# Edge stages of a graph block: loops over groups written out with constant group numbers

## The edit

Every loop of an edge stage on the five engines becomes a loop of the program that writes the kernel, so that each group has instructions of its own with constant numbers. `plain`, a wait on a semaphore that is always set, and the empty instruction ahead of each gather are taken out.

```diff
-        def plain(eng):
-            eng.wait_ge(s_on, 1)
...
         @block.sync
...
                 sp.wait_ge(s["scores"], g + 1)
-                plain(sp)
...
-            with sp.Fori(2, NG // 2) as i:
+            for i in range(2, NG // 2):
                 for q in range(2):
                     step(2 * i + q, q, i)
...
                     pool.wait_ge(s["msg"], 16 * g + k + 1)
-                    pool.nop(nofuse=True)
                     nc.gpsimd.indirect_dma_start(
...
-            with pool.Fori(0, NG // 2) as i:
+            for i in range(0, NG // 2):
                 for q in range(2):
                     gather(2 * i + q, q)
...
-            with vec.Fori(0, NG // 2 - 1) as i:
+            for i in range(0, NG // 2 - 1):
                 step(2 * i, 0, i)
                 step(2 * i + 1, 1, i)
...
                 act.wait_ge(s["window"], 16 * g + k + 1)
                 act.wait_ge(s["sum"], 16 * g + 16 + k + 1)
-                plain(act)
...
-            with act.Fori(1, NG // 2 - 2) as i:
+            for i in range(1, NG // 2 - 2):
                 step(2 * i, 0, i)
                 step(2 * i + 1, 1, i)
...
-            with pe.Fori(1, NG // 2 - 1) as i:
+            for i in range(1, NG // 2 - 1):
                 step(2 * i, 0, i)
                 step(2 * i + 1, 1, i)
```

More of the change, by code:

```diff
@@ L733, in one_hots @@
                     vec.wait_ge(s[f"rel{q}"], 16 * i + 16)
-                plain(vec)
                 if r == 3:
```

## What the kernel has to compute

```python
def gat_conv(x, src, dst, edge_attr, W, att_src, att_dst, W_e, att_e, bias, n_nodes):
    xp = (x @ W).reshape(-1, Hh, C)                       # 8 heads of 32
    alpha = leaky_relu(a_src[src] + a_dst[dst] + a_edge, 0.2)
    m = segment_max(alpha, dst, num_segments=n_nodes)
    ex = exp(alpha - m[dst])
    denom = segment_sum(ex, dst, num_segments=n_nodes)
    alpha = ex / (denom[dst] + 1e-16)
    return segment_sum(xp[src] * alpha[:, :, None], dst, num_segments=n_nodes) + bias

xn = layernorm(x)
h = relu(gat_conv(relu(xn), ...)); h = gat_conv(h, ...)   # two edge stages
x = x + (h + xn) + linear_attention(xn)
x = x + top2_of_6_experts(layernorm(x))
```

## The kernel as it stood

| | us |
|---|---|
| median of 3 runs | 3894.82 |
| profiled execution, span | 3896.2 |
| TensorE matmuls busy | 2654.0 (68%) |
| weight loads busy | 2243.8 (58%) |
| VectorE busy | 2154.7 (55%) |
| GpSimd busy | 2020.7 (52%) |
| ScalarE busy | 1173.1 (30%) |

### One profiled run, no edit

One profiled execution on the slowest core, in us unless ns is written; L12 is line 12 of the kernel. 1 busy time (PEld: TensorE's weight loads), 2 busy tenths in 40 slices (PEclk: granted clock), 3 DMA queues, 4 the chain that ended last, 5 costly groups with the idle time before them and its releaser, 6 DMA issues. The chain is left out here.

```text
span 3896.2 us, 76131 instructions
## 1 busy us (share of the span) xinstructions
PE 2654.0 (68%) x15613; PEld 2243.8 (58%) x15614; DVE 2154.7 (55%) x6066; ACT 1173.1 (30%) x4747; POOL 2020.7 (52%) x2269
## 2 busy tenths in 40 slices
PE   6466677677676666684666666666666666659988
PEld 4355555556565555563555555555555556548877
DVE  6355555555554555561555555555555556675655
ACT  3133333333332333342222222222222223442222
POOL 3555455545455454436455555555555554635665
PEclk8677676776677777787677767777777767779999
DMA  9533343433333433314444444444444443454443
GB/s 252 144 112 110 109 122 111 115 112 113 107 111 110 116 111 107 108 52 125 114 118 129 117 127 121 118 131 117 131 115 127 124 116 94 143 151 149 152 119 97
DMA packets 282186, 473.15 MB, mean 121 GB/s; under 512 B 69124, under 2 KB 191644, under 8 KB 282116
## 3 DMA queue, kind: packets, MB, share of 16 engines
q0 software_dynamic: 96912, 288.68, 26.8%
q1 hardware_dynamic: 120884, 137.12, 12.0%
q10 hardware_dynamic: 64320, 46.56, 3.8%
HBM read 398.47 MB, written 75.78 MB: 122 GB/s over the span
## 5 line engine op out<-in xcount | busy, mean ns | idle before, releaser
L717 POOL DMA_INDIRECT e_rows<-table,e_idx x1664 | 1585.7, 953 | 1469.8 <-DVE e_msg L758 1006.6
L1101 PE MATMUL e_ps_sum<-e_hot,e_msg 128*128 128x129 f32 x6656 | 1456.5, 369 | 955.6 <-ACT parts L956 479.6
L1101 PEld LDWEIGHTS e_ps_sum<-e_hot,e_msg 128*128 128x128 f32 x6656 | 1209.5, 261 | 1142.1 <-ACT parts L956 622.2
L955 ACT ACTIVATE acc<-e_ps_sum 128x256 f32 x1664 | 640.5, 385 | 2094.7 <-remote 936.3
L737 DVE TENSOR_TENSOR e_hot<-e_ps_pr,rel 128x512 f32<-128x512 f32 x416 | 286.4, 689 | 932.4 <-PE e_ps_sum L1101 494.8
L758 DVE TENSOR_TENSOR e_msg<-e_rows,e_ps_pr 128x256 f32<-128x256 f32 x1664 | 655.3, 414 | 82.0 <-issue 9.9
L956 ACT ACTIVATE parts<-e_ps_sum 128x4 f32 (+1 forms) x1664 | 279.5, 168 | 0.0
L1083 PE MATMUL e_ps_al<-e_dst_score,e_hotT 128*128 x3328 | 249.0, 181 | 43.7 <-issue 42.4
L1083 PEld LDWEIGHTS e_ps_al<-e_dst_score,e_hotT 128*128 128x128 bf16 x3328 | 223.4, 104 | 87.3 <-issue 45.4
L748 DVE TENSOR_SCALAR e_hotT<-e_relb,pcolf 128x512 bf16<-128x512 bf16 x416 | 149.9, 360 | 52.2 <-remote 36.3
L2295 ACT ACTIVATE x_h<-x,eb 128x128 f32<-128x128 f32 x216 | 67.7, 364 | 271.4 <-PE x L2369 232.6
(11 more groups left out here) (370 smaller groups left out, 3380.9 us busy)
## 6 DMA issues: line engine op xcount, KB each, us to landing
e_relb<-rel_rows SPq DMA_DIRECT2D x104, 512.0 KB
e_rows<-table,e_idx POOLq DMA_INDIRECT x1664
e_eattr<-in_edge_b SPq DMA_DIRECT2D x104, 128.0 KB
e_xT<-turned_x ACTq DMA_DIRECT2D x100, 128.0 KB
e_xr<-in_x ACTq DMA_DIRECT2D x100, 128.0 KB
node<-l_row SPq DMA_DIRECT2D x25, 512.0 KB, 3.1
table<-t_row SPq DMA_DIRECT2D x25, 276.0 KB
table<-j_row SPq DMA_DIRECT2D x25, 276.0 KB, 2.5
```

Of the source, the lines that this page charges most:

```text
L717: nc.gpsimd.indirect_dma_start(out=rows[q][:, k, :], out_offset=None, in_=table[0:NP], in_offset=bass.IndirectOffsetOnAxis(ap=idx[:, q, k: ...
L955: nc.scalar.activation(acc[:, :, bass.ds(at[k], P)], ps_sum[(k + q) % 3][:, :, 0:P], ACT.Copy).then_inc(s["window"], 1)
L1101: op = nc.tensor.matmul(ps_sum[(k + q) % 3][:, a, 0:WIN], msg[:, k % RM, a * P:a * P + P], hot[:, q, k, :], start=(a == 0), stop=True, ski ...
```

## On the chip

Run time went down by 4.3%.

The kernel after the change takes 3732.64 us (median of 4 runs, 3723.76 to 3740.71) against 3894.42 us for the kernel before on the same chip (4 runs, 3885.41 to 3909.32). The ratio is 0.9573 with an interval of 0.9551 to 0.9595: 162 us less, where 570 us were forecast. The time lies above the forecast range.

A forecast was written before the change was run, and what follows sets the result against it. The prediction took the two edge stages, stretched by hand-over between engines, to bound the kernel. Saving 2 us plus 3.5 us a group, 5.5 us times 104 groups, gives 570 us: 3895 less 570 is about 3325 us, range 3080 to 3720.

The forecast's parts named there:

- The edge stages set the time: Two edge stages: gathers busy 1585.7 us and idle 1469.8 us, 29.4 us a group; engine hand-over stretches a group.
- Register arithmetic costs ScalarE 0.13 us a tile, 2 us a group: ScalarE's back-to-back tiles in the loop: spacing falls from 0.63 to 0.50 us, counted for 16 tiles a group.
- The 1664 empty instructions are among the things removed: GpSimd in the edge stages: empty instructions go along with register arithmetic, jumps back and extra waits; no separate size.
- Of two ScalarE stalls, 10.5 us a group, a third goes, 3.5 us: ScalarE's loop: stalls of 5.34 us at a group's first tile and 5.21 us around its eleventh; 3.5 us expected to go.
- A group written with constants stalled for 10.21 us too: ScalarE in a group written with constants before the change: 10.21 us stall, so not every stall belongs to the loop.
- The strongest way to slower, about 4195 us: Edge stages: unrolled code new in every group stalls 10.21 us, adding 2.9 us a group, 300 us; slower chance 0.11.

## Looking back

### Why the prediction was wrong in size and right in sign

**The main cause.** The change took 162 us (3894.42 to 3732.64 us) off the hand-overs between engines (from VectorE's message to the gather that waits for it 0.27 us in place of 0.76 us, and less register work and waiting on the other engines), and left the long stalls that limit the edge stages, because those are no matter of loops and registers.

While GpSimd issues indexed gathers one after another, TensorE's results are handed on late: after four or more gathers in a row ScalarE, standing idle, began to copy a product's bank over 1 us after the product's recorded end in 52% of 180 cases of the kernel after, 2.76 us on the mean; with no such row in 3%. ScalarE waits for these results, the next products for ScalarE, and VectorE for those products. What TensorE itself waits for comes promptly beside the same rows: its products began 0.06 us after VectorE's message and 0.14 us after ScalarE's copies.

With plain transfers of as many bytes in place of the indexed gathers no update of TensorE was over 1 us late, the stretches of over 1 us in which no compute engine runs a tile instruction fell from 587 us to 29.9 us, and the kernel took 2708.02 us. With indexed gathers of the very rows that those transfers fetched it took 3732.61 us.

**Step by step.**

1. *The edge stages set the time, and hand-over between engines stretches a group from the gathers' 15.2 us to 29.4 us.* Right as to the place. Practically all of the gain lies there (170.3 of 174.2 us of the profiled spans), and with plain transfers in place of the gathers a group falls to (901.4 + 964.8) / 104 = 17.9 us, busy and idle time of their issue.

2. *Register arithmetic costs ScalarE 0.13 us a tile, 2 us a group.* The most frequent spacing of its back-to-back tiles did go from 0.63 to 0.50 us, and the waits put down to ScalarE itself from 138.2 to 14.5 us. The whole gain is about 1.6 us a group (162 / 104), near the term's size, but it isn't this engine's term. With GpSimd's loop alone written out and its empty instruction taken out the kernel took 3789.77 us, 109.6 us less than before; with all of the change but that part it took 3800.59 us, 98.8 us less. Together they gave less than this sum, as fits engines that wait for each other in a ring; this reason was not tested by itself.

3. *The 1664 empty instructions are among the things removed*, but they got no price. They were the largest single item that a run isolated: one of them put back ahead of each gather costs 62 us (3794.64 us), and the median time from the message's update to the gather goes from 259 back to 743 ns. Ahead of a gather that waits, this time lies on the ring; back-to-back gathers keep their 0.30 us gap either way.

4. *Of two ScalarE stalls, 10.5 us a group, a third goes, 3.5 us; nothing in the data asks for them.* This is the step that failed. It was 364 us of the forecast 570 (3.5 x 104), and the stretches of over 1 us in which no compute engine runs a tile instruction went only from 595 to 587 us, ScalarE's waits for TensorE's banks from 1657.6 to 1615.7 us. That the banks were filled was read from the recorded ends of TensorE's products; the updates that ScalarE waits for came later. In the stall of 10.06 us in the kernel after, the last product's recorded end is 855.97 us, its update 863.86 us, and ScalarE and SyncE go on at 863.90 and 863.97 us. The Trainium skill, in Perfetto Trace Analysis, section Tensor Engine Instruction (MATMUL, LD_WEIGHTS), says that the profiler estimates a matmul's end from its size and the delay of SBUF, and that the semaphore update follows when PSUM has acknowledged the writes. The 7.89 us between the two in this trace agree that they are different events.

5. *A group written with constants stalled for 10.21 us too, so not every stall belongs to the loop.* This was the right evidence, and it got too little weight: it spoke for a cause outside the loop, and the forecast still gave a third of the stalls to the loop. That stall of the kernel before also lies behind a row of gathers: the last of them starts at 208.88 us, and ScalarE goes on at 211.78 us.

6. *The strongest way to slower, about 4195 us: each group's code is met for the first time and stalls.* It didn't come: with the groups written out, instruction loads rose from 70 packets and 0.79 MB to 281 and 3.35 MB, but the stalls did not grow in sum (595 to 587 us).

**What stays open.** The runs show that the gather has to be an indexed one, not by which path it delays TensorE, nor whether TensorE's products themselves end late or only their updates. In the stall above, three products' updates follow 0.06 us apart, closer than the 0.71 us that one tile's products take; this points to held updates rather than held products, but is one example. Which engine's register work carries the 98.8 us was not separated. How the 1024.6 us of the plain transfers divide between prompt updates, an issue of 545 in place of 949 ns and a granted clock of 1.00 in place of 0.77 (300 to 1000 us) was not separated either.

### What to carry to other kernels

Before a stall is credited to waits, loops or registers, look at what every engine goes on with at its end: here ScalarE and SyncE went on within 0.1 us of each other after a row of GpSimd gathers, both waiting for TensorE, and cheaper waits left such stalls as they were (595 and 587 us). Price each removed instruction where a waiting chain runs through it: an empty instruction that makes a waiting gather start about half a microsecond later was worth 62 us, far less than half a microsecond for each of 1664 gathers. When two parts of a change shorten the same ring, their single gains (109.6 and 98.8 us) don't add up to the gain of both (162 us).

### What was not expected of the hardware

- Rows of indexed gathers on GpSimd and late results of TensorE go together: after four or more in a row ScalarE, standing idle, began its copy over 1 us after the product's recorded end in 52% of 180 cases, with plain transfers of the same bytes in none of 120. The other direction is not touched: TensorE began 0.06 us after VectorE's message and 0.14 us after ScalarE's copies beside the same rows. The Trainium skill says in SBUF — State Buffer, section Who interferes with whom, of the engines' ports into SBUF: "PE and ACT never wait on anyone." By that rule the gathers would cost TensorE nothing at these ports. Here ScalarE waited 10.06 us in the stall told above for results of TensorE that came late beside the gathers; no run shows whether those ports have a part in it.
- For the same 128 rows of a tile, an indexed gather keeps GpSimd busy for 949 ns and a plain transfer for 545 ns; where the rows lie changes neither this nor the time (3732.61 us with neighbouring rows).
- Operand addresses that TensorE takes from registers seem not to be free: the score products with a constant operand address, which then read one and the same block, made the kernel 90.5 us shorter (3642.14 us), although TensorE was busy for only 68% of the span with the register addresses. What the fixed block does by itself was not separated.
- Instruction loads grew by 2.56 MB with the written-out groups, and the stretches of over 1 us without a tile instruction on a compute engine did not grow with them (595 to 587 us).
